# Summing the squares of q on ScalarE instead of VectorE, and an earlier place for one addition, in an attention and feed-forward kernel

## Chip, cores and metric

The kernel runs on 8 cores of one Trainium2 chip, with no exchange between them: core 2b + i has batch b and half i of its queries. The metric is the device time of the slowest core in microseconds (us), as the median of several executions. One execution was taken by the hardware profiler, and all rows come from its slowest core, core 5.

## What is computed

```python
def layer(x):                                   # x: 4 x 1024 x 256, fp32
    xn = layernorm(x, g_norm)
    q, (k, v) = xn @ Wq, split(xn @ Wkv)        # 16 heads of 128; one shared k and v
    q, k = 4 * l2norm(q * 16), 4 * l2norm(k)    # l2norm(t) = t * rsqrt(sum(t * t) + 1e-12)
    out = softmax(q @ k.T) @ v                  # per head, over 1024 keys
    out = layernorm(out @ Wout, g_out)
    x = layernorm(x + out)
    gate, up = silu(x @ w_gate * s_gate), x @ w_up * s_up    # int8 weights, 256 -> 1024
    return layernorm(x + (gate * up) @ w_down * s_down)
```

The change touches `sum(t * t)` of q: for each of a core's 512 query rows and each head, the sum of 128 squares.

## The kernel before, in words

A core has 512 queries of its own and 1024 keys. Heads go in 8 pairs. A pair has 8 units (`STEPS`): units 0 to 3 belong to the even head, 4 to 7 to the odd one, and each covers 256 keys by 512 queries as a 128x1024 block. fp32 products are made from a high and a low part in three passes (`PASSES`).

Each engine has its instructions written out by hand in order, and semaphores tie them. In steady state (`for k in range(PAIRS - 2)`, `for s in range(STEPS)`) iteration k attends with pair k and prepares the q of pair k + 1. This order sets the work around the change:

- TensorE: at s = 0 `q_project(k + 1)` (24 matmuls at L1074, into `ps_aux`). It waits for `y_added` of the even head of the pair before, since `ps_aux` also holds the output projections, and for `wq_lo`, the low part of its weights. At each step come `scores` (L1100) for unit n + 2 and `second` (L1124), the product with v, for unit n. `second(n)` waits for `p_lo` of that unit. `denominators` and `project` (L1144) of the odd head of the pair before stand at s = 1 and 2, those of the even head at s = 4 and 6.
- ScalarE: at s = 0 `q_evac(k + 1)` squares the projected q into `q_sq` (L467) and copies it into `q32` (L472). `exps` of a unit is two activations of 128x1024 (L502, L503). After the exps of s = 1 and of s = 2 stands `q_scale` for the even and the odd head: four activations of 128x128 (L479) that multiply q32 by `rnorm`.
- VectorE: at s = 0 `q_norm_sum(k + 1)` (L658) adds up q_sq, 128x1024 to 128x8. For each unit `p_split` makes `p_lo` (L686) out of what exps wrote. `sum_unit`, `sum_first_units` and `sum_fold` (L697, L692, L703) add the exponentials up for the denominators. `q_turn` (L664) transposes blocks of the scaled q, after `p_split` at s = 1 and s = 2. SP's queue then issues the transfers (`q_move`) that finish the transpose. At s = 5 the order is `p_split`, `sum_unit(2k + 1, 3)`, `sum_fold`, `wq_split(k + 2)` (L712). At s = 6 `y_add(2k)` (L738, four instructions) and then `p_split`. `y_add` adds the even head's projection to `acc_y` and so frees `ps_aux`.
- GpSimd: `q_rsqrt` makes `rnorm` out of the sums (L373, L375), for all 8 columns at once. `p_sum_split` (L386, L388) stands behind it in its queue.

Iteration k = 0 and the last pair (after the loop) have the same parts in slightly other orders. The last pair doesn't use `q_scale` but `q_norm` on VectorE (L675). What comes before the loop (pair 0) sums its squares on VectorE by L658 in both kernels.

Of the kernel before, what the change touches and what calls it, by code (L numbers as in the profile page):

```python
# [7 lines left out]
def bass_mqa_postln_swiglu_core(nc, x, g_norm, w_q, w_kv, w_out, g_out,  # L8
# [11 lines left out]
    P = 128  # L20
    T, D = x.shape
    OWN = out.shape[0]
    DH = w_kv.shape[1] // 2
# [4 lines left out]
    NT, HT = T // P, OWN // P  # L28
# [37 lines left out]
    with ExitStack() as top:  # L66
# [174 lines left out]
            return (ps_s[0], ps_aux)[g // 2][:, (g % 2) * OWN:(g % 2 + 1) * OWN].rearrange("p (c t) -> p c t", c=C)  # L241

        def q_step(k, hd=1):
            return hd + 1 if k == 0 else k + 2

        def q_sums(of, k, hd):
            return of[:, :] if k else of[:, :].rearrange("p (t h) -> p h t", h=2)[:, hd]

        def by_pe(k):
            return k in (0, PAIRS - 1)  # L250
# [17 lines left out]
            return of.rearrange("p (t i b) -> p t i b", t=HT, i=QUADS)  # L268

        def q_units(of, k, hd):  # L270
            return (of[:, :].rearrange("p (n d) -> p n d", d=DH) if k else
                    of[:, :].rearrange("p (t h d) -> p h t d", h=2, d=DH)[:, hd])

        def down_out(t):

# [69 lines left out]
        @block.gpsimd  # L345
        def _(pool):
            nc.gpsimd.memset(ident[:, :], 0.0).then_inc(const_ready, 1)
            nc.gpsimd.memset(half_neg[:, :], -0.5).then_inc(const_ready, 1)
            for to, eps in ((ln_eps, LN_EPS), (k_eps, L2_EPS), (q_eps, Q_EPS)):
                nc.gpsimd.memset(to[:, :], eps).then_inc(const_ready, 1)  # L350
            pool.wait_ge(const_ready, CONSTS - 1)
            nc.gpsimd.affine_select(out=ident[:, :], in_=ident[:, :], compare_op=ALU.not_equal, fill=1.0,
                                    base=0, pattern=[[-1, P]], channel_multiplier=1).then_inc(const_ready, 1)

            def rsqrt(to, eps_to, of, eps, cols, ready, added, done, value):

                n = cols.stop - cols.start
                pool.wait_ge(ready, value)
                nc.gpsimd.tensor_tensor(eps_to[:, cols], of, eps[:, 0:n], ALU.add).then_inc(added, 1)
                pool.wait_ge(added, value)  # L360
                nc.gpsimd.tensor_tensor(to[:, cols], eps_to[:, cols], half_neg[:, 0:n], ALU.pow).then_inc(done, 1)

            def x_rstds(g):
                tiles_g = slice(g * PT, (g + 1) * PT)
                rsqrt(rstd, var_eps, mv[:, tiles_g, 1], ln_eps, tiles_g, x_mv, x_eps, x_rstd, g + 1)

            def k_rsqrt(i):
                rsqrt(k_rnorms, k_sumsq_eps, k_sumsq[:, part(i)], k_eps, part(i), k_sum, k_eps_added, k_rnorm, i + 1)

            def q_rsqrt(k, hd=1):  # L370
                pool.wait_ge(q_sum, q_step(k, hd))
                n = NT if k else HT
                nc.gpsimd.tensor_tensor(q_sums(sumsq_eps, k, hd), q_sums(sumsq, k, hd), q_eps[:, 0:n], ALU.add).then_inc(q_eps_added, 1)  # L373
                pool.wait_ge(q_eps_added, q_step(k, hd))
                nc.gpsimd.tensor_tensor(q_sums(rnorm, k, hd), q_sums(sumsq_eps, k, hd), half_neg[:, 0:n], ALU.pow).then_inc(q_rnorm, 1)  # L375

            def wq_split(k):
                pool.wait_ge(wq_hi, k + 1)
                nc.gpsimd.tensor_tensor(wq[k % 2][1][:, :, :], wq_raw[k % 2][:, :, :], wq[k % 2][0][:, :, :], ALU.subtract).then_inc(wq_lo, 1)

            def p_sum_split(e):

                pool.wait_ge(p_summed, e + 1)
                if e >= 2:
                    pool.wait_ge(den_mm, e - 1)
                nc.gpsimd.tensor_copy(p_sum_hl[e % 2][:, 0, :], p_sum[e % 2][:, :]).then_inc(p_sum_hi, 1)  # L386
                pool.wait_ge(p_sum_hi, e + 1)
                nc.gpsimd.tensor_tensor(p_sum_hl[e % 2][:, 1, :], p_sum[e % 2][:, :], p_sum_hl[e % 2][:, 0, :].bitcast(F32), ALU.subtract).then_inc(p_sum_lo, 1)  # L388

            for g in range(NT // PT):  # L390
                x_rstds(g)
            q_rsqrt(0, 0)
            q_rsqrt(0, 1)
            k_rsqrt(0)
            pool.wait_ge(q_normed, 2)
            wq_split(1)
            k_rsqrt(1)
            k_rsqrt(2)
            for k in range(PAIRS - 1):
                q_rsqrt(k + 1)  # L400
                p_sum_split(2 * k)
                if 2 * k + 1 < WHOLE:
                    p_sum_split(2 * k + 1)
            for e in range(WHOLE, WHOLE + SPLIT):
                p_sum_split(e)

            def row_rstds(g, i):
                cols = slice(g * PT, (g + 1) * PT)
                rsqrt(rstd, var_eps, mv[:, cols, 1], ln_eps, cols, post_mv, post_eps, post_rstd, 2 * g + i + 1)

            p_sum_split(WHOLE + 3)
            row_rstds(0, 0)
            row_rstds(0, 1)
            for e in range(WHOLE + 4, ITEMS):
                p_sum_split(e)
            for i in range(2):
                row_rstds(1, i)
            for t in range(HT):
                rsqrt(rstd, var_eps, mv[:, t:t + 1, 1], ln_eps, slice(t, t + 1), y_mv, y_eps, y_rstd, t + 1)

        @block.scalar
        def _(act):
# [39 lines left out]
            def q_evac(k, ps):  # L462
                act.wait_ge(q_mm, k + 1)
                if k >= 2:
                    act.wait_ge(q_turned, 2 * (k - 1))
                for hd in range(1 if k else 2):
                    act.activation(q_units(q_sq, k, hd), q_units(ps, k, hd), ACT.Square).then_inc(q_squared, 1)  # L467
                if by_pe(k):
                    act.activation(q32[:, :].rearrange("p (u a j) -> p u a j", a=B, j=QUADS),
                                   ps[:, :].rearrange("p (u j a) -> p u a j", a=B, j=QUADS), ACT.Copy).then_inc(q_copied, 1)  # L470
                else:
                    act.activation(q32[:, :], ps[:, :], ACT.Copy).then_inc(q_copied, 1)  # L472

            def q_scale(k, hd):
                act.wait_ge(q_rnorm, q_step(k))
                act.wait_ge(q_copied, k + 1)
                for t in range(HT):
                    u = 2 * t + hd
                    ins = act.activation(q32[:, u * DH:(u + 1) * DH], q32[:, u * DH:(u + 1) * DH], ACT.Copy, scale=rnorm[:, u:u + 1])  # L479
                ins.then_inc(q_scaled, 1)  # L480
# [51 lines left out]
            for k in range(PAIRS - 2):  # L532
                for s in range(STEPS):
# [6 lines left out]
                        out_split(2 * k)  # L540
                    if s == AT_Q:
                        q_evac(k + 1, ps_aux)
                    if s == AT_MOVED[0]:
                        qt_moved_evac(k + 1, 0)
                    exps(n)
                    if s in AT_SCALE:
                        q_scale(k + 1, AT_SCALE.index(s))
                    if s == AT_MOVED[1]:
# [7 lines left out]
            k, n = PAIRS - 2, LAST - UH  # L556
            out_split(2 * k - 1)
            q_evac(k + 1, ps_aux)
            exps(n + 2)
            exps(n + 3)  # L560
            exps(LAST)
# [37 lines left out]
        def _(dve):  # L599
# [53 lines left out]

            def q_norm_sum(k, hd=1):
                dve.wait_ge(q_squared, q_step(k, hd))
                if k >= 1:
                    dve.wait_ge(q_rnorm, q_step(k - 1))
                nc.vector.tensor_reduce(q_sums(sumsq, k, hd), q_units(q_sq, k, hd), AX.X, ALU.add).then_inc(q_sum, 1)  # L658

            def q_turn(k, hd):  # L660
# [9 lines left out]
            def q_norm(k, hd=1):  # L670

                dve.wait_ge(q_rnorm, q_step(k, hd))
                dve.wait_ge(q_copied, k + 1)
                n = NT if k else HT
                nc.vector.tensor_tensor(q_units(q32, k, hd), q_units(q32, k, hd),  # L675
                                        q_sums(rnorm, k, hd).unsqueeze(2).broadcast_to((P, n, DH)), ALU.mult).then_inc(q_normed, 1)

            def qt_split(k, hd, ps):
                dve.wait_ge(qt_hi, 2 * k + hd + 1)
# [113 lines left out]
            for k in range(PAIRS - 2):  # L793
                for s in range(STEPS):
                    n = STEPS * k + s + AHEAD
                    if s == 0:
                        if k >= 1:
                            out_split(2 * k - 1)
                        q_norm_sum(k + 1)
                    if s == 1 and k >= 1:  # L800
                        den_inverse(2 * k - 1)
                    if s == 2 and k >= 1:
# [2 lines left out]
                        out_split(2 * k)  # L805
                    if s == AT_QT[1]:
                        qt_moved_split(k + 1, 1)
                    if s == AT_Y_EVEN:
                        y_add(2 * k)
                    if s == AT_QT[0]:  # L810
                        qt_moved_split(k + 1, 0)
                    p_split(n)
# [11 lines left out]
                    if s == UH:  # L824
                        sum_unit(2 * k + 1, 2)
                    if s == UH + 1:
                        sum_unit(2 * k + 1, 3)
                        sum_fold(2 * k + 1)
                        if k + 2 < PAIRS:
# [64 lines left out]

            k, n = PAIRS - 2, LAST - UH
            out_split(2 * k - 1)
            q_norm_sum(k + 1)
            p_split(n + 2)
            q_norm(k + 1)
            den_inverse(2 * k - 1)  # L900
            p_split(n + 3)
            sum_unit(2 * k, 2)
# [138 lines left out]
        def _(pe):  # L1041
# [34 lines left out]
                ins.then_inc(q_mm, 1)  # L1076

            def q_transpose(k, hd, ps):
                pe.wait_ge(q_normed, hd + 1 if k == 0 else 3)
                for t in range(HT):  # L1080
                    ins = pe.transpose(ps[:, t * P:(t + 1) * P], q32[:, (2 * t + hd) * DH:(2 * t + hd + 1) * DH], ident[:, :])
                ins.then_inc(qt_mm, 1)
# [276 lines left out]
```

## Time and profile before

| what | value |
|---|---|
| median of 3 runs | 294.26 us (293.25 to 294.49) |
| the profiled execution: its time | 292.82 us |
| its span, first to last instruction, core 5 | 291.0 us (all cores 290.0 to 291.0) |
| busy: TensorE matmuls, VectorE, ScalarE, GpSimd | 272.3, 271.1, 201.6, 48.1 us |
| granted clock of TensorE, by core | 0.989 to 0.999 |

The profiled execution is 1.4 us below the median, and its time is 1.8 us more than its span. In rows of the trace "[0.69 <-ACT p_hi L503]" behind an instruction means that its engine sat idle for 0.69 us before it and that this producer released it. A duration is longer than the distance to the next start, since instructions on one engine overlap a little; below, that distance is called the pitch.

### The profile page before, as it was taken

To read this page: it belongs to the slowest core of one execution; us is meant where nothing else is said; L and a number is where in the kernel's file an instruction comes from. 1 tells how busy PE (TensorE), PEld (TensorE's weight loads), DVE (VectorE), ACT (ScalarE), POOL (GpSimd) and SP (SyncE) were. 2 spreads that over 40 slices of the span, in tenths; PEclk is the share of its full clock that TensorE was granted. 3 is DMA by queue.
4 is the path that set the end of the run, shared out by engine and by line. 5 is a ranking of instruction groups with operands and counts; after the bars stand their busy time and mean duration, and the time that the engine had idled before them with its cause. 6 is when DMAs were issued, how large, how long until landed. Compare 5 with 4: busy or idle time off the path is not lost.

```text
span 291.0 us, 4538 instructions; the slowest of 8 cores (290.0 to 291.0 us)
## 1 busy us (share of the span) xinstructions
PE 272.3 (94%) x1600; PEld 237.3 (82%) x1600; DVE 271.1 (93%) x448; ACT 201.6 (69%) x299; POOL 48.1 (17%) x97
## 2 busy tenths in 40 slices
PE   6799999999989998999899989998999999899991
PEld 4678888788878887888788878887899999799891
DVE  5898999989998999899989998999899999999794
ACT  1486998498869887988788858885748653525560
POOL 3372210120012001200120012001203100402022
PEclk9999999999999999999999999999999999999999
DMA  6671211011102110211021101110000000000011
GB/s 144 152 158 55 72 39 36 12 63 36 36 2 70 39 36 2 75 36 36 2 72 36 39 1 36 36 39 0 0 2 0 2 1 2 0 0 2 0 39 36
DMA packets 16935, 10.53 MB, mean 36 GB/s; under 512 B 4624, under 2 KB 16400, under 8 KB 16912
## 3 DMA queue, kind: packets, MB, share of 16 engines
q1 hardware_dynamic: 16640, 10.24, 13.6%
q8 instruction: 13, 0.21, 0.3%
q14 instruction: 10, 0.08, 0.1%
q10 hardware_dynamic: 272, 0.00, 0.1%
HBM read 6.56 MB, written 0.52 MB: 24 GB/s over the span
## 4 chain that ended last, share of the span: by engine, by line
DVE 50%; PE 20%; issue 17%; ACT 8%; DMA 2%; POOL 1%; DVEq 0%; SPq 0%; POOLq 0%
DVE p_lo L686 11%; DVE sum_a L697 10%; DVE acc_y L738 7%; PE ps_aux L1074 6%; PE ps_s L1218 3%; DVE q_turns L664 3%; DVE sum_a L692 3%; ACT p L502 2%; DMA wq_raw<-in_L_attn_Wq_dram 2%; ACT p_hi L503 2%; PE ps_out L1124 2%; PE ps_s L1100 2%; DVE oT_lo L731 2%; DVE sum_b L887 2%; DVE wq_lo L712 1%
## 5 line engine op out<-in xcount | busy, mean ns | idle before, releaser
L502 ACT ACTIVATE p<-ps_s 128x1024 f32<-128x1024 f32 x60 | 61.8, 1030 | 29.8 <-PE ps_s L1100 29.7
L686 DVE TENSOR_TENSOR p_lo<-p,p_hi 128x1024 fp32r<-128x1024 f32 x60 | 72.6, 1211 | 4.6 <-ACT p_hi L503 4.6
L503 ACT ACTIVATE p_hi<-ps_s 128x1024 fp32r<-128x1024 f32 x60 | 61.7, 1029 | 0.0
L1100 PE MATMUL ps_s<-qT_lo,kT_hi 128*128 128x512 f32 (+1 forms) x152 | 54.6, 359 | 0.2 <-DVE qT_lo L680 0.2
L1100 PE MATMUL ps_s<-qT_hi,kT_lo 128*128 128x512 f32 (+1 forms) x152 | 54.3, 357 | 0.0
L1100 PE MATMUL ps_s<-qT_hi,kT_hi 128*128 128x512 f32 (+1 forms) x152 | 54.2, 357 | 0.0
L1124 PE MATMUL ps_out<-p_hi,v_lo 128*128 128x512 f32 (+1 forms) x136 | 51.4, 378 | 0.0
L1124 PE MATMUL ps_out<-p_lo,v_hi 128*128 128x512 f32 (+1 forms) x136 | 50.1, 368 | 0.0
L1124 PE MATMUL ps_out<-p_hi,v_hi 128*128 128x512 f32 (+1 forms) x136 | 49.9, 367 | 0.0
L1100 PEld LDWEIGHTS ps_s<-qT_lo,kT_hi 128*128 128x128 f32 x152 | 28.6, 188 | 5.1 <-DVE qT_lo L680 0.6
L386 POOL CAST p_sum_hl<-p_sum 128x32 fp32r<-128x32 f32 x19 | 9.0, 475 | 143.3 <-DVE p_sum L703 143.3
L1100 PEld LDWEIGHTS ps_s<-qT_hi,kT_hi 128*128 128x128 f32 x152 | 28.6, 188 | 4.4
L1100 PEld LDWEIGHTS ps_s<-qT_hi,kT_lo 128*128 128x128 f32 x152 | 28.7, 189 | 4.2
L697 DVE TENSOR_TENSOR sum_a<-sum_a,p 128x1024 f32<-128x1024 f32 x26 | 31.3, 1204 | 0.0
L1124 PEld LDWEIGHTS ps_out<-p_lo,v_hi 128*128 128x128 f32 x136 | 25.6, 188 | 4.5
L1124 PEld LDWEIGHTS ps_out<-p_hi,v_lo 128*128 128x128 f32 x136 | 25.6, 188 | 3.7
L1124 PEld LDWEIGHTS ps_out<-p_hi,v_hi 128*128 128x128 f32 x136 | 25.7, 189 | 3.5
L738 DVE SCALAR_TENSOR_TENSOR acc_y<-ps_aux,rden,acc_y 128x256 f32<-128x256 f32 x58 | 23.9, 470 | 0.0
L1074 PE MATMUL ps_aux<-wq_lo,xnT_hi 128*128 128x256 f32 x56 | 16.5, 295 | 5.9 <-DVE acc_y L738 5.2
L1074 PEld LDWEIGHTS ps_aux<-wq_lo,xnT_hi 128*128 128x128 f32 x56 | 10.7, 190 | 8.6 <-DVE acc_y L738 7.3
L1144 PE MATMUL ps_aux<-wo_lo,oT_hi 128*128 128x256 f32 x62 | 17.6, 284 | 0.0
L1144 PE MATMUL ps_aux<-wo_hi,oT_hi 128*128 128x256 f32 x62 | 17.4, 281 | 0.0
(175 smaller groups left out, 576.1 us busy)
## 6 DMA issues: line engine op xcount, KB each, us to landing
qT<-q_turns SPq DMA_DIRECT2D x48, 64.0 KB, 2.1
wq_raw<-in_L_attn_Wq_dram SPq DMA_DIRECT2D x8, 256.0 KB, 3.9
wo_raw<-in_L_attn_Wout_dram SPq DMA_DIRECT2D x8, 256.0 KB, 3.1
x_own<-in_L_attn_x_dram SPq DMA_DIRECT2D x2, 256.0 KB, 3.8
x_other<-in_L_attn_x_dram SPq DMA_DIRECT2D x2, 256.0 KB, 5.1
out_dram<-y SPq DMA_DIRECT2D x4, 128.0 KB, 1.8
wkv_raw<-in_L_attn_Wkv_dram SPq DMA_DIRECT2D x1, 256.0 KB, 7.2
wi_gate<-in_L_ffn_w_gate_dram SPq DMA_DIRECT2D x1, 256.0 KB, 5.8
```

The source lines that it names most:

```text
L386: nc.gpsimd.tensor_copy(p_sum_hl[e % 2][:, 0, :], p_sum[e % 2][:, :]).then_inc(p_sum_hi, 1)
L502: act.activation(p32[n % NB][:, :], ps_s[n % 2][:, :], ACT.Exp, scale=SCALE)
L503: act.activation(p_hi[n % NB][:, :], ps_s[n % 2][:, :], ACT.Exp, scale=SCALE).then_inc(p_done, 1)
L664: nc.vector.transpose(turned(hd), q_blocks(hd)).then_inc(q_turned, 1)
L686: nc.vector.tensor_tensor(p_lo[n % NB][:, :], p32[n % NB][:, :], p_hi[n % NB][:, :], ALU.subtract).then_inc(p_lo_done, 1)
L692: nc.vector.tensor_tensor(sum_a[:, :], p32[0][:, :], p32[1][:, :], ALU.add).then_inc(a_done, 1)
L697: nc.vector.tensor_tensor(sum_a[:, :], sum_a[:, :], p32[j][:, :], ALU.add).then_inc(a_done, 1)
L738: return nc.vector.scalar_tensor_tensor(out=acc_y[:, t, :], in0=ps, scalar=r, in1=acc_y[:, t, :], op0=ALU.mult, op1=ALU.add)
L1074: ins = pe.matmul(ps[:, t * 2 * DH:(t + 1) * 2 * DH], xnT[a][:, c, t * P:(t + 1) * P], wq[k % 2][w][:, c, :], start=(c == 0 and m == 0), s ...
L1100: ins = pe.matmul(ps_s[n % 2][:, j * (W // per):(j + 1) * (W // per)], kT[a][:, (j0 + j) * P:(j0 + j + 1) * P], qT[k % 2][w][:, hd, q], st ...
L1124: ins = pe.matmul(ps_out[:, q], v[a][:, t, :], (p_hi, p_lo)[w][n % NB][:, j * (W // per):(j + 1) * (W // per)], start=(t == 0 and m == 0), ...
L1144: ins = pe.matmul(y_ps(e)[:, i * D:(i + 1) * D], oT[e % 2][a][:, t * P:(t + 1) * P], wo[k % 2][w][:, hd, :], start=(m == 0), stop=(m == 2))
```

## The change

For every pair but the first, ScalarE's one 128x1024 squaring and VectorE's reduction go. In their place ScalarE runs, for each of the two heads, four squarings of 128x128 from q32, each with `accum_out`, which gives the sum along the row. The four of the even head stand right after the copy into q32, ahead of the exps of s = 0. The four of the odd head stand right after these exps. GpSimd makes rnorm for each head by itself (4 columns twice for 8 once), and `q_scale` waits for its own head. For the last pair both groups stand ahead of the exps, and VectorE's normalisation is cut in two. `y_add(2k)` moves from s = 6 on VectorE into s = 5, behind `p_split` and ahead of `sum_unit(2k + 1, 3)`.

```diff
         def q_step(k, hd=1):
-            return hd + 1 if k == 0 else k + 2
+            return 2 * k + hd + 1
...
             def q_rsqrt(k, hd=1):
                 pool.wait_ge(q_sum, q_step(k, hd))
-                n = NT if k else HT
-                nc.gpsimd.tensor_tensor(q_sums(sumsq_eps, k, hd), q_sums(sumsq, k, hd), q_eps[:, 0:n], ALU.add).then_inc(q_eps_added, 1)
+                if k >= 2:
+                    pool.wait_ge(q_scaled, 2 * (k - 2) + hd + 1)
+                nc.gpsimd.tensor_tensor(q_sums(sumsq_eps, k, hd), q_sums(sumsq, k, hd), q_eps[:, 0:HT], ALU.add).then_inc(q_eps_added, 1)
...
             for k in range(PAIRS - 1):
-                q_rsqrt(k + 1)
+                for hd in range(2):
+                    q_rsqrt(k + 1, hd)
...
-                for hd in range(1 if k else 2):
+                for hd in range(0 if k else 2):
                     act.activation(q_units(q_sq, k, hd), q_units(ps, k, hd), ACT.Square).then_inc(q_squared, 1)
...
+            def q_square_sums(k, hd):
+                act.wait_ge(q_copied, k + 1)
+                for t in range(HT):
+                    u = 2 * t + hd
+                    ins = act.activation(q_sq[:, u * DH:(u + 1) * DH], q32[:, u * DH:(u + 1) * DH], ACT.Square, accum_out=sumsq[:, u:u + 1])
+                ins.then_inc(q_sum, 1)
+
             def q_scale(k, hd):
-                act.wait_ge(q_rnorm, q_step(k))
+                act.wait_ge(q_rnorm, q_step(k, hd))
...
                     if s == AT_Q:
                         q_evac(k + 1, ps_aux)
+                        q_square_sums(k + 1, 0)
...
                     exps(n)
+                    if s == AT_Q:
+                        q_square_sums(k + 1, 1)
...
             q_evac(k + 1, ps_aux)
+            for hd in range(2):
+                q_square_sums(k + 1, hd)
             exps(n + 2)
...
             def q_norm_sum(k, hd=1):
                 dve.wait_ge(q_squared, q_step(k, hd))
-                if k >= 1:
-                    dve.wait_ge(q_rnorm, q_step(k - 1))
...
-                        q_norm_sum(k + 1)
...
-                    if s == AT_Y_EVEN:
-                        y_add(2 * k)
...
                     if s == UH + 1:
+                        y_add(2 * k)
                         sum_unit(2 * k + 1, 3)
                         sum_fold(2 * k + 1)
...
-            q_norm_sum(k + 1)
             p_split(n + 2)
-            q_norm(k + 1)
+            for hd in range(2):
+                q_norm(k + 1, hd)
...
-                pe.wait_ge(q_normed, hd + 1 if k == 0 else 3)
+                pe.wait_ge(q_normed, hd + 1 if k == 0 else hd + 3)
```

## Rows read from the trace of the kernel before

**Rows 1.** Who waited for whom, whole span: us in total, times, longest

```profile
PE ps_aux L1074 <- DVE acc_y L738: 5.2, 5, 1.0
```

**Rows 2.** Stretches: length; busy PE, PEld, DVE, ACT, POOL; clock; DMA share, GB/s

```profile
54.72:84.12 29.40, 28.36 (x147) 23.89 (x147) 28.50 (x40) 23.78 (x34) 3.14 (x6) 1.00 0.13 36
...
113.52:142.91 29.39, 28.36 (x146) 23.89 (x146) 28.49 (x40) 24.38 (x35) 3.14 (x6) 1.00 0.14 37
```

**Rows 3.** TensorE in order of time, 113 to 143 us: start, us, what

```profile
113.52 0.39 PE L1074 MATMUL ps_aux<-wq_lo,xnT_hi 128*128 128x256 f32 x1 [1.04 <-DVE acc_y L738]
...
116.49 0.40 PE L1100 MATMUL ps_s<-qT_lo,kT_hi 128*128 128x512 f32 x1
...
130.51 0.48 PE L1124 MATMUL ps_out<-p_hi,v_lo 128*128 128x512 f32 x1
...
137.44 0.28 PE L1144 MATMUL ps_aux<-wo_hi,oT_hi 128*128 128x256 f32 x1
...
142.91 0.39 PE L1074 MATMUL ps_aux<-wq_lo,xnT_hi 128*128 128x256 f32 x1 [1.04 <-DVE acc_y L738]
```

**Rows 4.** ScalarE in order of time, same stretch

```profile
116.69 1.03 ACT L467 ACTIVATE q_sq<-ps_aux 128x1024 f32<-128x1024 f32 x1 [1.66 <-PE ps_aux L1074]
117.61 1.02 ACT L472 ACTIVATE q<-ps_aux 128x1024 f32<-128x1024 f32 x1
118.51 1.03 ACT L502 ACTIVATE p<-ps_s 128x1024 f32<-128x1024 f32 x1
119.41 1.05 ACT L503 ACTIVATE p_hi<-ps_s 128x1024 fp32r<-128x1024 f32 x1
120.84 1.03 ACT L502 ACTIVATE p<-ps_s 128x1024 f32<-128x1024 f32 x1 [0.38 <-PE ps_s L1100]
...
122.67 1.27 ACT L479 ACTIVATE q<-q,rnorm 128x128 f32<-128x128 f32 x4
```

**Rows 5.** VectorE in order of time, same stretch

```profile
118.59 1.21 DVE L658 TENSOR_REDUCE sumsq<-q_sq 128x8 f32<-128x1024 f32 x1
120.49 1.23 DVE L686 TENSOR_TENSOR p_lo<-p,p_hi 128x1024 fp32r<-128x1024 f32 x1 [0.69 <-ACT p_hi L503]
...
124.50 0.70 DVE L664 STREAM_TRANSPOSE q_turns<-q 128x512 f32<-128x512 f32 x1
...
129.04 1.22 DVE L686 TENSOR_TENSOR p_lo<-p,p_hi 128x1024 fp32r<-128x1024 f32 x1
...
138.22 1.22 DVE L697 TENSOR_TENSOR sum_a<-sum_a,p 128x1024 f32<-128x1024 f32 x1
...
140.64 0.65 DVE L712 TENSOR_TENSOR wq_lo<-wq_raw,wq_hi 128x512 fp32r<-128x512 f32 x1
141.21 1.65 DVE L738 SCALAR_TENSOR_TENSOR acc_y<-ps_aux,rden,acc_y 128x256 f32<-128x256 f32 x4
```

**Rows 6.** ScalarE and VectorE in iteration k = 0 and in the last pair

```profile
30.64 1.04 ACT L467 ACTIVATE q_sq<-ps_aux 128x1024 f32<-128x1024 f32 x1
...
37.86 0.70 DVE L664 STREAM_TRANSPOSE q_turns<-q 128x512 f32<-128x512 f32 x1
...
204.91 1.03 ACT L467 ACTIVATE q_sq<-ps_aux 128x1024 f32<-128x1024 f32 x1 [3.12 <-PE ps_aux L1074]
...
208.71 1.23 DVE L686 TENSOR_TENSOR p_lo<-p,p_hi 128x1024 fp32r<-128x1024 f32 x1 [0.69 <-ACT p_hi L503]
```

**Rows 7.** ScalarE's short instructions in order of time

```profile
20.22 0.38 ACT L455 ACTIVATE k_sq<-ps_aux 128x256 f32<-128x256 f32 x1
20.50 0.38 ACT L456 ACTIVATE v_hi<-ps_aux 128x256 fp32r<-128x256 f32 x1
...
253.01 0.20 ACT L573 ACTIVATE silu_out<-half_neg 128x1 f32<-128x1 f32 x1
253.12 0.38 ACT L509 ACTIVATE oT_hi<-ps_out 128x256 fp32r<-128x256 f32 x1
```

**Rows 8.** GpSimd's power for four columns, pair 0

```profile
15.81 1.05 POOL L375 TENSOR_TENSOR rnorm<-sumsq_eps,half_neg 128x4 f32<-128x4 f32 x1
```

More of the change, by code:

```diff
@@ L243, in q_step @@
         def q_step(k, hd=1):
-            return hd + 1 if k == 0 else k + 2
+            return 2 * k + hd + 1
         def q_sums(of, k, hd):
-            return of[:, :] if k else of[:, :].rearrange("p (t h) -> p h t", h=2)[:, hd]
+            return of[:, :].rearrange("p (t h) -> p h t", h=2)[:, hd]
         def by_pe(k):
@@ L270, in q_units @@
         def q_units(of, k, hd):
-            return (of[:, :].rearrange("p (n d) -> p n d", d=DH) if k else
-                    of[:, :].rearrange("p (t h d) -> p h t d", h=2, d=DH)[:, hd])
+            return of[:, :].rearrange("p (t h d) -> p h t d", h=2, d=DH)[:, hd]
         def down_out(t):
@@ L371, in q_rsqrt @@
                 pool.wait_ge(q_sum, q_step(k, hd))
-                n = NT if k else HT
-                nc.gpsimd.tensor_tensor(q_sums(sumsq_eps, k, hd), q_sums(sumsq, k, hd), q_eps[:, 0:n], ALU.add).then_inc(q_eps_added, 1)
+                if k >= 2:
+                    pool.wait_ge(q_scaled, 2 * (k - 2) + hd + 1)
+                nc.gpsimd.tensor_tensor(q_sums(sumsq_eps, k, hd), q_sums(sumsq, k, hd), q_eps[:, 0:HT], ALU.add).then_inc(q_eps_added, 1)
                 pool.wait_ge(q_eps_added, q_step(k, hd))
-                nc.gpsimd.tensor_tensor(q_sums(rnorm, k, hd), q_sums(sumsq_eps, k, hd), half_neg[:, 0:n], ALU.pow).then_inc(q_rnorm, 1)
+                nc.gpsimd.tensor_tensor(q_sums(rnorm, k, hd), q_sums(sumsq_eps, k, hd), half_neg[:, 0:HT], ALU.pow).then_inc(q_rnorm, 1)
             def wq_split(k):
@@ L673, in q_norm @@
                 dve.wait_ge(q_copied, k + 1)
-                n = NT if k else HT
                 nc.vector.tensor_tensor(q_units(q32, k, hd), q_units(q32, k, hd),
-                                        q_sums(rnorm, k, hd).unsqueeze(2).broadcast_to((P, n, DH)), ALU.mult).then_inc(q_normed, 1)
+                                        q_sums(rnorm, k, hd).unsqueeze(2).broadcast_to((P, HT, DH)), ALU.mult).then_inc(q_normed, 1)
             def qt_split(k, hd, ps):
```

## The prediction

> **What bounds the kernel now.** I read the waits first. In the steady state the only wait of TensorE that repeats is one of 1.04 us, once a pair, at the first matmul of the q projection, behind the even head's addition on VectorE; there are five, 5.2 us in total [rows 1]. The kernel runs in a loop from one q projection to the next: five loops of 29.39 to 29.42 us (54.72 to 201.74 us). In one TensorE is busy for 28.36 us, VectorE for 28.49 and ScalarE for 24.38, at granted clock 1.00, which is 2.4 GHz [rows 2]. So both TensorE and VectorE are nearly full, and the question is which chain closes the loop.
>
> I followed one loop in order of time, from 113.52 to 142.91 us. The projection starts at 113.52, and the first score matmul behind it at 116.49, 2.97 us later [rows 3]. ScalarE sees the projection done at 116.69: square, copy, two exponentials, which end at 120.46 [rows 4]. VectorE idles for 0.69 us and starts `p_split` at 120.49. From there on it has no idle time (the listing has no bracket) up to the end of the addition at 142.86 [rows 5]. The next projection starts 0.05 us later [rows 3]. So the loop is: projection 3.17 us to ScalarE, ScalarE 3.80 us to VectorE, VectorE 22.37 us, and 0.05. VectorE's own work is *not* the whole bound, since it has 0.69 us of idle time within the loop, right behind the operation that the change removes: the reduction at 118.59 ends at 119.80, and what comes next waits for ScalarE anyway [rows 5].
>
> **The change part by part.** Call c the pitch of one squaring of 128x128 with its sum. There are eight in a pair.
>
> *VectorE's reduction goes.* It ends 0.69 us before ScalarE's exponentials arrive [rows 5]. Its 1.21 us turn into idle time at the same place, unless ScalarE arrives earlier. Worth 0.
>
> *ScalarE's chain.* The copy now comes first, at 116.69. The sums read what the copy wrote, behind a semaphore, so the overlap with the next instruction is lost: 1.02 us and about 0.03 for the semaphore give 117.74. Four sums: 117.74 + 4c. Exponentials: their end is 1.95 us after their start (118.51 to 120.46), so 119.69 + 4c, and VectorE starts at 119.72 + 4c. It was 120.49, so up to c = 0.19 this is no loss. Behind the exponentials (pitch of the two 1.83 us, from 120.84 to 122.67 [rows 4]) now stand four sums more, then the exponentials of s = 1 (1.83), then `q_scale` of the even head (1.27 [rows 4]). That is 117.74 + 4c + 1.83 + 4c + 1.83 + 1.27 = 122.67 + 8c, and with 0.02 for the semaphore VectorE's `q_turn` can start at 122.69 + 8c. By VectorE's own work it can start at 119.72 + 4c + 4.01 = 123.73 + 4c, where 4.01 is the distance from 120.49 to 124.50 [rows 5]. Before, it started at 124.50. The later of the two decides: VectorE's below c = 0.26, with no change at 0.19, and ScalarE's above. There a loop costs 8c - 1.81 us more than before.
>
> *What follows `q_turn`.* VectorE has no idle time behind it, so everything there shifts with it. The `p_split` of s = 2 ended 5.76 us behind the turn's start (130.26, from the start at 129.04 and its duration), and TensorE began the `second` that needs it at 130.51 [rows 3, 5]. So TensorE, with 0.25 us in hand, will stall there too. That isn't added, as it still waits at the next projection: VectorE's end remains last. Later exponentials shift by the same 8c or less and stay ahead of VectorE.
>
> *`y_add` earlier.* Its slot begins at 138.22, and the projection that it reads has its last matmul at 137.44 to 137.72, so it need not wait (0.5 us in hand; TensorE shifts less than VectorE, so this doesn't shrink) [rows 3, 5]. It takes about 1.6 us. It moves past `sum_unit`, `sum_fold` and `wq_split`, and these end that much later. Now the next q projection also waits for `wq_lo` of just that `wq_split(k + 2)`: in iteration k + 1 it asks for count k + 3, which the split in s = 5 of iteration k gives. Before, the split ended at 141.29 and the addition at 142.86. After, the addition is done at about 139.8 and the split at about 142.86. The last of the same four pieces of work ends at the same time, so the move is worth 0, and the wait only changes its name to `wq_lo`. What else is queued behind: GpSimd's split of the odd head's sums starts 1.6 us later, but is used only at s = 1 of the next iteration; SP's next weight load waits for `wq_lo`, and is used an iteration later. No transfer is added.
>
> *GpSimd.* Two powers of 4 columns (1.05 us each [rows 8]) for one of 8. The even head's sums are there at 117.74 + 4c and rnorm about 1.4 us on, before `q_scale` asks at 121.40 + 8c. Hidden; without this cover it would cost that 1.4 us. The new wait on `q_scaled` is for the pair before, long done.
>
> *Iteration k = 0.* ScalarE has no idle time here: 30.64 + 1.05 + 8c + 2 x 1.83 + 1.27 + 0.02 = 36.64 + 8c for the turn, which started at 37.86 [rows 6]: 8c - 1.22.
>
> *The last pair.* Both groups stand ahead of the exponentials: 204.91 + 1.05 + 8c + 1.95 + 0.03 = 207.94 + 8c, where `p_split` started at 208.71 [rows 6]: 8c - 0.77. Behind it VectorE's listing has no idle time for the rest of the attention part, so it goes to the end. The normalisation cut in two costs 0.1 us or so more and gains as much from rnorm being ready.
>
> Sum: (8c - 1.22) + 5(8c - 1.81) + (8c - 0.77) = 56c - 11.0 us.
>
> **What is c?** No row has an `accum_out` on ScalarE. Below: a squaring alone. 128x256 has a pitch of 0.28 us [rows 7], 128x1024 one of 0.90 [rows 4], so 0.00081 us a column and 0.18 us for 128. `q_scale`'s 128x128 has 0.29 (1.17 / 4), with a per-row scale. The sum has to be written out to a 128x1 target of its own, and the nearest row for that is the 128x1 activation: duration 0.20, pitch 0.11 [rows 7]. If it is hidden as neighbours are, c = 0.18 + 0.11 = 0.29. If it must wait until the squaring has drained, both count in full: 0.28 (0.38 less 128 columns) + 0.20 = 0.48. I take the middle, 0.39, since no row is nearer to either. With `q_scale`'s full 0.40 it would be 0.60, the outermost value.
>
> At 0.39: 56 x 0.39 - 11.0 = +10.8 us, so 303.6 against the profiled 292.82, and with its 1.4 us to the median 305.1. A loop is then 29.4 + 1.3 = 30.7 us. At 0.29: +5.2, 299.5. At 0.48: +15.9, 310.1. At 0.60: +22.6, 316.9.
>
> The Trainium skill ("ScalarE: Activation LUTs", section "What ACT_TABLE_LOAD costs") puts an activation with immediate scale at 186 ns + 0.833 ns a column and the overlap of neighbours at 93 ns. This trace agrees for 128x1024 (1.03 us against 1.04). By it alone c would be an estimated 0.20, and the time that of rival 1. For VectorE the skill ("VectorE: DVE Perf Modes", section "Two Vector instructions with no wait between them") takes an operation that writes out its accumulator as two instructions; were ScalarE built the same way, that would speak against rival 1. No run here shows it yet.
>
> **Rivals.**
> 1. *The sum is free* (c = 0.18 to 0.20). For it: no row shows a price. Against: it must be written. Then VectorE's path decides the loops: 123.73 + 4c is 124.45 to 124.53 against 124.50, nothing; k = 0 costs 0.2 to 0.4 and the last pair 0.7 to 0.8. About +1 us: 295.3, within 0.5%. Chance 0.08.
> 2. *Serial and dear* (c from 0.50 to 0.60): drain, read and writing out all in full: +17 to +22.6, 311 to 317. Chance 0.12.
> 3. *Faster: ScalarE hands over earlier.* If a sum cost only 0.11 us, the pitch of the smallest activation, `p_split` would start at 120.16 and the turn at 124.17, 0.33 earlier in each of five loops; with k = 0 -0.3 and the last pair +0.1 that is -1.9, 292.4. It decides below c = 0.12 only. A 128x256 with 0.28 speaks against. Chance 0.02.
> 4. *Faster: the earlier addition frees the projection.* If the split of the weights were done before it, TensorE's 1.04 us would go in five loops: -5.2, 289. The order in the code and the equal ends speak against. It needs c at 0.19 or below as well, as otherwise `q_turn` comes later than before. Chance 0.02.
>
> My forecast (c 0.25 to 0.50) has 0.76.
>
> **Range.** 0.50 gives 311.3, and c near 0.27 gives 298.4. I reach to 297.5 and 313, which leaves out rival 1, the two faster ones and the worst of rival 2, some 0.18. Half a per cent (1.5 us) is about what a measurement of this kernel can tell from no change. Faster 0.04, same 0.10, slower 0.86.
>
> **What would show it.** Right: the projection's wait now goes to `wq_lo` and not to `acc_y`, and is about as long. VectorE's idle time ahead of the first `p_split` of a pair grows from 0.69 to about 2.7 us (1.21 + 0.69 + 4c - 0.77), and one of about 0.5 us appears ahead of the next one (the exponentials of s = 1 end at 121.52 + 8c = 124.64; VectorE is ready 2.88 us, 4.01 less a `p_split` of 1.13, behind its start, at 122.60 + 4c = 124.16). TensorE waits for p_lo at s = 2, some 1 us. VectorE is busy for some 27.3 us of a loop, ScalarE for 26 to 27. Wrong: a loop of 29.4 or less, or a pitch of the sums outside 0.27 to 0.50. A clock below 1.00 in the loops would break the sum as well; I expect none, as the gaps of TensorE stay near 1 us each.

## The result, and the profile after

The changed kernel takes 299.82 us (median of 4 executions, 299.66 to 301.22), the kernel before 293.91 (4 executions, 293.25 to 294.49). The ratio is 1.020, with a 95% interval of 1.016 to 1.024: 5.9 us slower. The forecast was 305.1 us (297.5 to 313.0), slower with a chance of 0.86. So the way and the range held, and the size was forecast at nearly twice what it is. In some executions, of the kernel before too, the cores of one die show a lower granted clock and the time is longer (315.6 us with 0.82, for instance); medians and ratios here and below leave these out.

The profiled execution took 299.88 us. Its slowest core is core 0, span 298.1 us, and the rows below are of that core. First ScalarE in one loop of the changed kernel, in order of time (start, duration, what), against [rows 4]:

```profile
120.16 1.03 ACT L473 ACTIVATE q<-ps_aux 128x1024 f32<-128x1024 f32 x1 [1.89 <-PE ps_aux L1082]
121.22 0.31 ACT L479 ACTIVATE q_sq<-q 128x128 f32<-128x128 f32 x1
121.43 0.18 ACT L479 ACTIVATION_READ_ACCUMULATOR q_sq<-q 128x1 f32 x1
121.52 0.29 ACT L479 ACTIVATE q_sq<-q 128x128 f32<-128x128 f32 x1
...
122.40 1.00 ACT L510 ACTIVATE p<-ps_s 128x1024 f32<-128x1024 f32 x1
...
124.21 0.30 ACT L479 ACTIVATE q_sq<-q 128x128 f32<-128x128 f32 x1
...
125.38 1.02 ACT L510 ACTIVATE p<-ps_s 128x1024 f32<-128x1024 f32 x1
126.29 1.02 ACT L511 ACTIVATE p_hi<-ps_s 128x1024 fp32r<-128x1024 f32 x1
127.19 1.28 ACT L487 ACTIVATE q<-q,rnorm 128x128 f32<-128x128 f32 x4
```

One squaring with its sum is two instructions, and they overlap: 0.21 us from the squaring to the read of the accumulator, 0.09 from there to the next squaring. Four take 121.22 to 122.40, which is 0.295 us each. This is c, and it lies at the lower of the two bounds worked out from [rows 4, 7] (0.29), not in the middle.

VectorE in the same loop, against [rows 5]:

```profile
121.47 0.68 DVE L741 TENSOR_TENSOR oT_lo<-ps_out,oT_hi 128x512 fp32r<-128x512 f32 x1
124.35 1.23 DVE L696 TENSOR_TENSOR p_lo<-p,p_hi 128x1024 fp32r<-128x1024 f32 x1 [2.20 <-ACT p_hi L511]
...
127.34 1.23 DVE L696 TENSOR_TENSOR p_lo<-p,p_hi 128x1024 fp32r<-128x1024 f32 x1
128.51 0.71 DVE L675 STREAM_TRANSPOSE q_turns<-q 128x512 f32<-128x512 f32 x1
...
146.23 0.65 DVE L722 TENSOR_TENSOR wq_lo<-wq_raw,wq_hi 128x512 fp32r<-128x512 f32 x1
```

From ScalarE's start on the new q to the start of `q_turn` it is now 128.51 - 120.16 = 8.35 us; before it was 124.50 - 116.69 = 7.81 [rows 4, 5]. That is 0.54 us, and 8c - 1.81 at c = 0.295 gives 0.55. The reduction is gone, and the idle time ahead of the first `p_split` has grown from 0.69 to 2.20 us.

TensorE's start on two projections, against [rows 3], and the length and busy times of that loop (columns as in [rows 2]):

```profile
117.01 0.36 PE L1082 MATMUL ps_aux<-wq_lo,xnT_hi 128*128 128x256 f32 x1 [1.29 <-DVE wq_lo L722]
147.03 0.36 PE L1082 MATMUL ps_aux<-wq_lo,xnT_hi 128*128 128x256 f32 x1 [1.29 <-DVE wq_lo L722]
```

```profile
117.01:147.03 30.02, 28.60 (x147) 23.78 (x147) 27.59 (x39) 25.77 (x50) 5.59 (x8) 1.00 0.15 35
```

The wait has changed its name from `acc_y` to `wq_lo` and is still there. A loop takes 30.02 us, 0.62 more than before. VectorE works 0.9 us less in it and is no earlier.

Where the 7.1 us between the two profiled executions lie: 0.9 us ahead of the projection of k = 0 (which the change doesn't touch; the profile's page has a granted clock of 7 tenths in its second slice there, and of 9 before; that this is the cause isn't shown), 1.3 in k = 0 (28.87 us from projection to projection against 27.53), 3.1 in the five loops, 1.8 from the last pair on (91.0 against 89.3 us to the end). Without the first, 6.2 us remain, beside 5.9 by the medians.

### The profile page after: what moved, and what is told of

It reads as the page before. It is cut to its first block, busy times and chain, and to the rows that moved or that the text cites. A ratio compares the mean times of both kernels' runs of the same rounds, so it can differ in the third digit from the quotient of the medians.

```text
span 298.1 us, 4657 instructions; the slowest of 8 cores (295.9 to 298.1 us)
## 1 busy us (share of the span) xinstructions
PE 274.4 (92%) x1600; PEld 237.7 (80%) x1600; DVE 264.6 (89%) x442; ACT 211.4 (71%) x404; POOL 63.4 (21%) x111
## 3 DMA queue, kind: packets, MB, share of 16 engines
q1 hardware_dynamic: 16640, 10.24, 13.6%
## 4 chain that ended last, share of the span: by engine, by line
DVE 40%; PE 27%; issue 15%; ACT 14%; POOL 2%; DMA 1%; DVEq 0%; POOLq 0%
DVE p_lo L696 9%; PE ps_aux L1082 7%; DVE acc_y L748 7%; DVE sum_a L707 5%; PE ps_s L1108 5%; PE ps_out L1132 4%; ACT q_sq L479 4%; PE ps_s L1226 3%; ACT p_hi L511 3%; ACT p L510 3%; DVE sum_a L702 2%; DVE sum_b L895 2%; DVE oT_lo L741 2%; PE ps_s L1082 2%; ACT q L487 1%
## 5 line engine op out<-in xcount | busy, mean ns | idle before, releaser
L1108 PEld LDWEIGHTS ps_s<-qT_lo,kT_hi 128*128 128x128 f32 x152 | 28.7, 189 | 5.6 <-DVE qT_lo L690 0.8
L1108 PEld LDWEIGHTS ps_s<-qT_hi,kT_lo 128*128 128x128 f32 x152 | 28.7, 189 | 4.2
L373 POOL TENSOR_TENSOR sumsq_eps<-sumsq,q_eps 128x4 f32<-128x4 f32 x16 | 9.3, 584 | 46.0 <-ACT q_sq L479 43.9
```

The source lines that it names most:

```text
L1108: ins = pe.matmul(ps_s[n % 2][:, j * (W // per):(j + 1) * (W // per)], kT[a][:, (j0 + j) * P:(j0 + j + 1) * P], qT[k % 2][w][:, hd, q], st ...
```

## The experiments

Each run is compared with executions of the kernel before on the same chip: the ratio with its 95% interval, then the median. These executions of the kernel before had medians of 292.8 to 293.7 us, a little below the 293.9 from which the expected times are counted, so the ratio is the surer number. "Loop" is the time between TensorE's starts on two q projections in the steady state, 29.40 before and 30.02 after. Rows and loops of these runs are of core 0, rows of the kernel before of core 5 as above. Where the first of the five loops is shorter than the others, it is given by itself.

**Is the move of the addition worth anything?** Done alone on the kernel before:

```diff
-                    if s == AT_Y_EVEN:
-                        y_add(2 * k)
...
                     if s == UH + 1:
+                        y_add(2 * k)
                         sum_unit(2 * k + 1, 3)
```

> The kernel before with the addition of the even head moved into s = 5 ahead of sum_unit, and nothing else. My theory: the move is worth nothing, since the split of the q weights now ends where the addition ended and the next projection waits for it. Time of before, 293.9, within 0.5 us; the loop stays at 29.4 us and the projection's wait of about 1 us goes over to wq_lo. Rival (the earlier addition frees the projection): 1.04 us less in five loops, 288.7.

Measured: 1.0015 (0.9991 to 1.0038), 293.35 us, loop 29.47. And undone alone in the changed kernel:

> The changed kernel with the addition back at s = 6. My theory: no difference from the changed kernel, 299.8 within 0.5 us, the wait again on acc_y. Rival (the place of the addition is worth something once VectorE has slack): 1 us or more slower than the changed kernel, 301 or more.

Measured: 1.017 (1.014 to 1.020), 298.62 us, loop 29.95. The wait is on `acc_y` again, and the interval overlaps that of the changed kernel, though the time itself lies 0.7 us below the 299.8 within 0.5 that I expected. The move gains nothing, with or without slack on VectorE; by the loops it costs 0.07 us, as much in one kernel as in the other.

**Is the time of VectorE's reduction worth anything?** Shortened:

```diff
-                nc.vector.tensor_reduce(q_sums(sumsq, k, hd), q_units(q_sq, k, hd), AX.X, ALU.add)
+                nc.vector.tensor_reduce(q_sums(sumsq, k, hd), q_units(q_sq, k, hd)[:, :, 0:(32 if k else DH)], AX.X, ALU.add)
```

> The kernel before with VectorE's reduction of pairs 1 to 7 over only 32 of each 128 squares, so that a part of the sum is left out (the rest of the kernel does the same work). My theory: its time turns into idle time ahead of p_split; time of before, 293.9, within 0.5 us, idle time there 0.7 + 0.8 = 1.5 us. Rival (VectorE's work bounds the loop): 7 x 0.8 = -5.6 us, 288.3.

Measured: 0.9992 (0.9965 to 1.0018), 292.65 us, loop 29.40. VectorE in a loop of it:

```profile
118.34 0.41 DVE L658 TENSOR_REDUCE sumsq<-q_sq 128x8 f32<-128x256 f32 x1
120.25 1.22 DVE L686 TENSOR_TENSOR p_lo<-p,p_hi 128x1024 fp32r<-128x1024 f32 x1 [1.50 <-ACT p_hi L503]
```

0.8 us less work, 0.8 us more idle time, nothing gained. Then the other way, a second reduction ahead of the real one:

```diff
+                if k:
+                    nc.vector.tensor_reduce(spare[:, :], q_units(q_sq, k, hd), AX.X, ALU.add)
                 nc.vector.tensor_reduce(q_sums(sumsq, k, hd), q_units(q_sq, k, hd), AX.X, ALU.add).then_inc(q_sum, 1)
```

> The kernel before with VectorE's reduction of the squares of pairs 1 to 7 made twice, the first one into a spare tile. My theory: the reduction lies inside an idle time of 0.69 us a loop (0.45 in k = 0), so of the second one's 1.13 us only 0.44 us counts in five loops and in the last pair, 0.68 in k = 0: +3.3 us, 297.2. Rival (VectorE's work bounds the loop): 7 x 1.13 = +7.9 us, 301.8.

Measured: 1.053 (1.050 to 1.056), 308.92 us, loop 31.23. Both theories missed: 15.9 us is twice what even the rival allowed. On core 0, k = 0 takes 33.0 us and the loop behind it 30.88 (on five of the eight cores k = 0 takes 31.4; why they differ isn't known). The traces show a chain that neither had. GpSimd, ScalarE and VectorE in a loop of this kernel:

```profile
128.54 2.25 POOL L374 TENSOR_TENSOR sumsq_eps<-sumsq,q_eps 128x8 f32<-128x8 f32 x1 [8.70 <-DVE sumsq L661]
130.87 1.64 POOL L376 TENSOR_TENSOR rnorm<-sumsq_eps,half_neg 128x8 f32<-128x8 f32 x1
```

```profile
132.54 1.28 ACT L480 ACTIVATE q<-q,rnorm 128x128 f32<-128x128 f32 x4 [2.22 <-POOL rnorm L376]
```

```profile
128.38 1.21 DVE L689 TENSOR_TENSOR p_lo<-p,p_hi 128x1024 fp32r<-128x1024 f32 x1
129.51 1.21 DVE L700 TENSOR_TENSOR sum_a<-sum_a,p 128x1024 f32<-128x1024 f32 x1
130.65 0.21 DVE L724 TENSOR_TENSOR den_own<-ps_aux,quad_of 128x64 f32<-128x64 f32 x1
...
131.24 1.21 DVE L689 TENSOR_TENSOR p_lo<-p,p_hi 128x1024 fp32r<-128x1024 f32 x1
133.85 0.71 DVE L667 STREAM_TRANSPOSE q_turns<-q 128x512 f32<-128x512 f32 x1 [1.40 <-ACT q L480]
```

GpSimd's addition of 8 columns takes 2.25 us here. It ends at 130.79, just behind the end of two VectorE operations in a row that read both inputs from SBUF (130.72). In the kernel before the same addition took 0.20 us:

```profile
119.88 0.20 POOL L373 TENSOR_TENSOR sumsq_eps<-sumsq,q_eps 128x8 f32<-128x8 f32 x1 [7.58 <-DVE sumsq L658]
120.16 1.64 POOL L375 TENSOR_TENSOR rnorm<-sumsq_eps,half_neg 128x8 f32<-128x8 f32 x1
```

There it fell into VectorE's idle time of 0.69 us (119.80 to 120.49 [rows 5]). In k = 0 of b_red_twice it took 3.38 us, behind three such VectorE operations. So rnorm came late, then `q_scale`, then `q_turn`. I call this theory G. A test of it keeps VectorE's work and changes what GpSimd's addition runs beside, so the real reduction went first and the spare one behind it:

> The kernel before with the reduction made twice as in b_red_twice, but with the real one first and the spare one behind it. VectorE has the same work; GpSimd's addition behind the real reduction then meets a reduction (one input in SBUF) and not a p_split (two). Theory G (b_red_twice lost its time through GpSimd, whose addition of 8 columns took 2.25 us against 0.20 beside VectorE's two-input operations, and so through rnorm, q_scale and q_turn): the addition takes 0.2 us again, only what exceeds VectorE's idle time counts, and the time is +3 to +4 us over before, 296.5 to 298. Rival V (VectorE's own added work cost the 15.9 us of b_red_twice): as b_red_twice, about 309.

Measured: 1.0065 (1.0042 to 1.0088), 295.26 us, loop 29.74. GpSimd again:

```profile
120.55 0.20 POOL L374 TENSOR_TENSOR sumsq_eps<-sumsq,q_eps 128x8 f32<-128x8 f32 x1 [7.57 <-DVE sumsq L659]
120.83 1.64 POOL L376 TENSOR_TENSOR rnorm<-sumsq_eps,half_neg 128x8 f32<-128x8 f32 x1
```

The same instructions in another order give back 13.6 us of 15.9. Beside the spare reduction, with its one input, the addition is short. The swap changes a second thing: the sums are ready a reduction (1.13 us) earlier. The rows of b_red_twice tell the two apart. With the usual 0.28 us to the power and 1.64 for it, rnorm would have been there at 130.46 and `q_scale` done at 131.74, before VectorE was through with the `p_split` ahead of `q_turn` (132.45). So the late sums alone would have cost nothing there, and the 1.40 us of idle time are the slow addition's. With the 0.44 of VectorE's own added work they give 1.84 us, and the loop is 1.83 longer than before. What remains after the swap is 0.34 us a loop, a bit less than the 0.44 by which the second reduction exceeds the idle time. In all it is 1.9 us by the ratio, below the 3 to 4 that I expected: the last pair hardly pays (89.4 us to the end against 89.3).

**Is it the price of the sum?** `accum_out` left out of the changed kernel, all else kept:

```diff
-                    ins = act.activation(..., ACT.Square, accum_out=sumsq[:, u:u + 1])
+                    ins = act.activation(..., ACT.Square)
```

> The changed kernel with its 56 squarings kept but without accum_out, so that the sums of pairs 1 to 7 are left out (rnorm stays that of pair 0). My theory: the pitch of one falls from 0.295 to 0.20 us, VectorE's own path becomes the later one in the loops, and the time falls to about 295.0 (k = 0 +0.4, last pair +0.8 over before). A loop takes 29.4 to 29.5 us. Rival (the place of the squarings or the order of copy and sums costs, not the price of the sum): 299.8, as the changed kernel.

Measured: 1.0091 (1.0062 to 1.0119), 295.57 us, loop 29.48 to 29.49. ScalarE:

```profile
117.15 0.91 ACT L479 ACTIVATE q_sq<-q 128x128 f32<-128x128 f32 x4
117.97 1.01 ACT L510 ACTIVATE p<-ps_s 128x1024 f32<-128x1024 f32 x1
```

0.82 us for four, 0.205 each. The read of the accumulator costs 0.09 us of pitch, 56 times. Over its own runs of the kernel before this version has +2.7 us and the changed kernel +5.9, so the read accounts for 3.2 us by the medians, and the two intervals leave room for about 1.5 us more or less. By the traces it is 4.2: 0.7 in k = 0 (28.87 against 28.14), 2.7 in the loops and 0.8 from the last pair on. The squarings themselves cost nearly nothing in the loops: 0.08 us over before, as much as the wait on `wq_lo` alone cost in b_y_add. In k = 0 and from the last pair on they still cost 0.6 and 0.9 us.

**Is it the place of the sums?**

```diff
                         q_evac(k + 1, ps_aux)
-                        q_square_sums(k + 1, 0)
...
                     exps(n)
                     if s == AT_Q:
-                        q_square_sums(k + 1, 1)
+                        q_square_sums(k + 1, 0)
                     if s in AT_SCALE:
                         q_scale(k + 1, AT_SCALE.index(s))
+                    if s == AT_SCALE[0]:
+                        q_square_sums(k + 1, 1)
```

> The changed kernel with the same sums in other places of ScalarE's order: those of the even head behind the exponentials of s = 0, those of the odd head behind q_scale of the even head. Only one group of four then stands ahead of q_turn, so it can start at 122.69 + 4c = 123.87 on the clock of the loop of before (124.50 there). My theory: five loops of about 28.9 us, k = 0 as before, the last pair still +1.6: about 293.0. Rival (ScalarE's added work counts wherever it stands): 299.8.

Measured: 1.0215 (1.0169 to 1.0260), 299.28 us, loop 29.88. My number missed by 6 us. ScalarE and GpSimd in a loop of it:

```profile
120.52 1.03 ACT L510 ACTIVATE p<-ps_s 128x1024 f32<-128x1024 f32 x1 [0.36 <-DVE sum_a L703]
...
126.03 1.28 ACT L487 ACTIVATE q<-q,rnorm 128x128 f32<-128x128 f32 x4 [0.59 <-POOL rnorm L375]
```

```profile
123.69 1.22 POOL L373 TENSOR_TENSOR sumsq_eps<-sumsq,q_eps 128x4 f32<-128x4 f32 x1 [6.59 <-ACT q_sq L479]
124.99 1.01 POOL L375 TENSOR_TENSOR rnorm<-sumsq_eps,half_neg 128x4 f32<-128x4 f32 x1
```

Two covers were gone in the loops. The exponentials, now 4c earlier, wait 0.36 us for a buffer that VectorE's `sum_first_units` is still reading. And rnorm is late: GpSimd starts on sums that came later and takes 1.22 us for an addition of 0.20, beside a `p_split` and a `sum_unit`; `q_scale` waits 0.59 us. Together these are the 1.0 us by which a loop exceeds the 28.9 expected. And k = 0, which I expected unchanged at 27.53 us, takes 29.75, more than the 28.87 of the changed kernel. ScalarE is nearly full there, and behind the later sums VectorE waits 1.1 us for exponentials and TensorE 0.5 us for `qT_lo`; how the 2.2 us come about was not followed further. The rival's number came out; its reason, that ScalarE's added work counts wherever it stands, may hold in k = 0 but not in the loops.

**Is it the order in s = 5?** `wq_split` moved up behind the addition, in the changed kernel and in the kernel before:

```diff
                     if s == UH + 1:
                         y_add(2 * k)
+                        if k + 2 < PAIRS:
+                            wq_split(k + 2)
                         sum_unit(2 * k + 1, 3)
                         sum_fold(2 * k + 1)
-                        if k + 2 < PAIRS:
-                            wq_split(k + 2)
```

> The changed kernel with wq_split(k + 2) moved up too, right behind the addition and ahead of sum_unit. The next projection then waits for neither. My theory: the chain from q_turn to the projection is 2.3 us shorter, and TensorE's own work with a short stall at the second of s = 2 sets the loop: 28.7 to 29.0 us, and about 293.5 in all. Rival (nothing, as VectorE is the bound): 299.8.

Measured: 0.992 (0.989 to 0.995), 290.92 us, loop 28.45 to 28.48, below the 28.7 to 29.0 expected. It is faster than the kernel before. TensorE no longer waits at the projection, and it is busy for 28.33 us of a loop (columns as in [rows 2]):

```profile
111.03:139.48 28.45, 28.33 (x147) 23.86 (x146) 27.54 (x39) 25.81 (x50) 5.95 (x8) 1.00 0.14 37
```

> The kernel before with both the addition and wq_split(k + 2) ahead of sum_unit in s = 5; the squares are still reduced on VectorE. My theory: TensorE's wait at the projection goes, and VectorE's 28.5 us of work set the loop: 28.5 to 28.6 us, 5 x -0.85 and up to -1 in k = 0: about 289. Rival (the order in s = 5 is worth nothing): 293.9.

Measured: 1.015 (1.011 to 1.019), 297.29 us, loop 29.90 (the first 29.35). It missed on the other side of no change. VectorE has no idle time behind the reduction here, so GpSimd finds no gap:

```profile
119.67 1.11 POOL L373 TENSOR_TENSOR sumsq_eps<-sumsq,q_eps 128x8 f32<-128x8 f32 x1 [4.62 <-DVE sumsq L658]
120.86 2.50 POOL L375 TENSOR_TENSOR rnorm<-sumsq_eps,half_neg 128x8 f32<-128x8 f32 x1
```

```profile
124.71 0.71 DVE L664 STREAM_TRANSPOSE q_turns<-q 128x512 f32<-128x512 f32 x1 [1.12 <-ACT q L479]
130.53 0.50 PE L1123 MATMUL ps_out<-p_hi,v_lo 128*128 128x512 f32 x1 [0.83 <-DVE p_lo L686]
```

3.7 us instead of 1.9; `q_turn` comes after 1.12 us of idle time, and TensorE waits 0.83 us for the `p_lo` behind it. Theory G again, so again with one swap, the reduction ahead of `out_split`, whose one input is in PSUM:

```diff
+                        q_norm_sum(k + 1)
                         if k >= 1:
                             out_split(2 * k - 1)
-                        q_norm_sum(k + 1)
```

> b_y_add_wq with the reduction of the squares ahead of out_split (which has one input in PSUM) at s = 0, and nothing else. Theory G: GpSimd's addition and power behind the reduction then take some 2 us and not 3.7, q_scale and q_turn are in time, the loop falls from 29.9 to between 28.5 and 28.8 us and the time from 297.3 to about 290. Rival V (the sum of VectorE's work and the order in s = 5 set the loop of b_y_add_wq): unchanged, 297.3.

Measured: 0.992 (0.989 to 0.995), 291.21 us, loop 28.66 to 28.70 (the first 28.18). GpSimd in the same place:

```profile
117.31 0.20 POOL L373 TENSOR_TENSOR sumsq_eps<-sumsq,q_eps 128x8 f32<-128x8 f32 x1 [4.03 <-DVE sumsq L658]
117.58 1.64 POOL L375 TENSOR_TENSOR rnorm<-sumsq_eps,half_neg 128x8 f32<-128x8 f32 x1
```

Its two operations take 1.9 us again, the idle time at `q_turn` is gone, and the loop is 1.2 us shorter by the place of one instruction. The sums also come 0.6 us earlier here; as above, that isn't what counts: with 0.28 and 1.64 us on GpSimd, `q_scale` of b_y_add_wq would have ended at 122.87, before the `p_split` ahead of its `q_turn` (123.59). The last pair, whose order I left, still pays: 92.4 us from its projection to the end, against 89.3 before. Its addition takes 1.12 us again, and VectorE's normalisation waits 1.81 us for rnorm.

This run and a_wq have the same order in s = 5 and differ in where the squares are summed: 28.46 us a loop on ScalarE, 28.68 on VectorE with the reduction in its better place. So with the weights' split moved too, the sums on ScalarE gain 0.2 us a loop.

**All together.**

> The changed kernel with the late places of the sums and wq_split(k + 2) ahead of sum_unit. My theory: neither the chain through q_turn nor that through the weights is late any more, and TensorE's work alone sets the loop at 28.35 to 28.5 us; with the last pair still +1.6 about 290.3. Rival (the reduction's place doesn't matter once the order in s = 5 is mended): the time of the kernel before with that order, whatever that is.

Measured: 0.988 (0.985 to 0.992), 289.97 us, loop 28.40 to 28.45 (the first 28.25), as forecast.

> As a_late_wq, but the last pair's squares are made by two activations and reduced on VectorE again, in halves. My theory: the eight sums ahead of the exponentials cost the last pair 1.6 us, and this gives about 1.4 back: 288.9, the fastest of all. Rival (the last pair's delay is hidden): no difference from a_late_wq.

Measured: 0.985 (0.983 to 0.988), 289.72 us, loop 28.39 to 28.45 (the first 28.24). It has the lowest time of all, 1.5% below the kernel before, but the 1.4 us of the last pair didn't come: its interval overlaps that of a_late_wq, and the profiled executions have 90.9 and 91.0 us from the last projection to the end. The first `p_split` is earlier, but the second half of the normalisation then waits 0.91 us for rnorm:

```profile
206.18 1.33 POOL L375 TENSOR_TENSOR rnorm<-sumsq_eps,half_neg 128x4 f32<-128x4 f32 x1
```

```profile
205.97 0.68 DVE L684 TENSOR_TENSOR q<-q,rnorm 128x512 f32<-128x512 f32 x1
207.55 0.69 DVE L684 TENSOR_TENSOR q<-q,rnorm 128x512 f32<-128x512 f32 x1 [0.91 <-POOL rnorm L375]
```

This shows one part of where it went; what the rest is, and how the tail would look with everything in its best place, was not run.

## Why the prediction was right, and where it was off

- *VectorE's reduction is worth 0.* Right: b_red_short removed most of it for no gain, and 0.69 us of idle time became 2.20.
- *ScalarE's chain sets `q_turn`, at 8c - 1.81 us a loop.* Right in form and number: 0.54 measured for 0.55 at the measured c. The rest of the 0.62 us is at the projection, which starts 0.15 us behind the end of `wq_split` and started 0.05 behind the addition.
- *c.* This is the step that was off. I had bounds of 0.29 and 0.48 and took 0.39; it is 0.295. The sum is 56c - 11.0, so 0.095 us on c is 5.3 us: all of the difference between +10.8 and +5.5, beside 5.9 measured. The reason for the middle was that no row decides. But every row of ScalarE's neighbours at hand showed overlap ([rows 4], [rows 7]: 0.20 us long, 0.11 apart), and none showed a drain without a semaphore between them. The lower bound was the one that rows supported. The signs that hang on c moved with it, and I had put them too large: idle time ahead of the first `p_split` 2.20 us (2.7 forecast), none ahead of the next one in the loops (0.5), a wait of the weight load for `p_lo` at s = 2 of 0.4 (some 1), ScalarE busy for 25.8 us of a loop (26 to 27).
- *The addition's move is worth 0, and the wait goes to `wq_lo`.* Right, by two runs and the name of the wait (by the loops it costs 0.07 us). a_wq shows what it would have needed: the weights' split moved with it.
- *k = 0 and the last pair.* 1.3 and 1.8 us measured, 1.1 and 1.6 by their terms at c = 0.295.
- *GpSimd is hidden.* Right for this change, but the reason given was too thin. I took 1.4 us for rnorm from one row [rows 8]. In the changed kernel the odd head's addition takes 1.21 us, and `q_scale` still comes later. The same step was carried into the expectations of b_red_twice, a_late and b_y_add_wq as if it were fixed, and these missed by 12, 6 and 8 us. In the loops of the first and the third it is what the traces show; in a_late it is 0.59 us of the 1.0 a loop, and the buffer and k = 0 have the rest.
- *The rivals.* Rival 1 (the sum is free) is refuted by the row of the read of the accumulator and by a_no_sum, which without the read takes 295.6 us, near the 295.3 that rival 1 gave. Rivals 2 and 3 fall with c at 0.295, and rival 4 with b_y_add.

## What to carry to other kernels

Work taken off a full engine gains nothing where that engine waits directly behind it; look for the wait that closes the loop, and when one instruction is moved out of the way, check what else its consumer waits for, and where that now stands. Price an accumulating activation by the overlap that its neighbours show. And when something small on GpSimd lies between two engines, look at what VectorE runs beside it: its gap may be the cover that the small operation lives in.

## What the runs showed of the hardware

- An activation with `accum_out` on ScalarE is two instructions, 0.30 us (128x128) and 0.19 us, with a pitch of 0.295 together; without `accum_out` the squaring has 0.205. So the sum costs 0.09 us.
- GpSimd's addition of 4 or 8 columns takes 0.20 us in a VectorE gap, beside a `tensor_reduce` (b_red_then_spare) or beside an operation with one input in PSUM (b_y_add_wq_swap). Started behind the start of a VectorE `tensor_tensor` with both inputs in SBUF, it ends just behind the end of such an operation: after 0.45 to 1.2 us behind one (a_no_sum, a_late, b_y_add_wq), 2.25 behind the second and 3.38 behind the third in a row (b_red_twice). What decides behind which one isn't shown: b_y_add_wq and b_red_twice start it equally far into the same `p_split`, and it takes 1.11 and 2.25. In the first of these the power then took 2.50 instead of 1.64, so the two together need 3.7 and 4.0. VectorE's own durations didn't change (1.21 us). The Trainium skill ("SBUF — State Buffer", section "Who interferes with whom") says that a VectorE instruction with two SBUF inputs contends with a GpSimd instruction that reads SBUF, since the second input comes through a shared read interface, and that `tensor_reduce` doesn't; these numbers agree with both halves, and show that GpSimd may wait through several instructions in a row.
- ScalarE at 128x128: 0.205 us a squaring agrees with what the Trainium skill ("ScalarE: Activation LUTs", section "What ACT_TABLE_LOAD costs") gives for an activation with immediate scale less the overlap of neighbours, an estimated 0.20 for 128 columns.
